# The last pair of a cross-attention on a score bank, the last norm in halves, and weighted rows turned batch by batch

## The diff under test

The last pair of each cross-attention accumulates on bank 3 in place of bank 6, and the pair before it is projected behind the last pair's sums; `headsT` has two buffers. The first norm of the FFN (batch 0) is turned and copied one step earlier. The last norm of batch 1 is split into two halves of two tiles (`LN_F1`, `LN_F1E`). The slots come from a function of their own, and the softmax of the probabilities is behind all dispatch rows. The dispatch of batch 1 has banks 2 and 3. The weighted rows are turned by batch, in the steps of `DPT_AT`, and combined in the steps of `COMB_AT` (`YT_AT` is [3, 5, 6, 8, 9]). Each tile of a norm gives its own semaphore count, and TensorE waits tile by tile. The fillers in the routing go from 12, 8, 4, 6 to 6, 4, 6.

```diff
 YT_AT = [-(-P * (k + 1) // CAP) + 1 for k in range(NY)]
-DPT_FROM = 2
+DPT_AT = {2: (0, 1), 3: (2, 3), 4: (4,), 5: (5, 6), 6: (7, 8), 7: (9,)}
+COMB_AT = (YT_AT, [max(6, it) for it in YT_AT])
 LEVELS = 8
...
-LN_X, LN_GLA, LN_X0, LN_F0, LN_ATT, LN_X1, LN_F1 = range(7)
+LN_X, LN_GLA, LN_X0, LN_F0, LN_ATT, LN_X1, LN_F1, LN_F1E = range(8)
 LN_AT = {kb: n for n, kb in enumerate([
     (LN_X, 0), (LN_X, 1), (LN_GLA, 0), (LN_GLA, 1), (LN_X0, 0), (LN_X0, 1), (LN_F0, 0), (LN_F0, 1),
-    (LN_ATT, 0), (LN_X1, 0), (LN_ATT, 1), (LN_X1, 1), (LN_F1, 0), (LN_F1, 1)])}
+    (LN_ATT, 0), (LN_X1, 0), (LN_ATT, 1), (LN_X1, 1), (LN_F1, 0), (LN_F1, 1), (LN_F1E, 1)])}
+def rows(k, b):
+
+    if b and k in (LN_F1, LN_F1E):
+        return b * TPB + (2 if k == LN_F1E else 0), 2
+    return b * TPB, TPB
+
+
 def norm_before(k, b):
+    k = LN_F1 if k == LN_F1E else k
     return max([n + 1 for (_, bb), n in LN_AT.items() if bb == b and n < LN_AT[k, b]], default=0)
+
+def pair_bank(p):
+
+    return 3 if p == NPAIR - 1 else 6
 UNITS = [(b, e) for b in range(B) for e in range(E0)]
...
 FILL_GLA = (10, 3, 4, 3, 4)
-FILL_ROUTING = (12, 8, 4, 6)
+FILL_ROUTING = (6, 4, 6)
 def program(nc, x, early, glamask, work, half, padmask, keymask, keyrows, ffn0, ffn1, out):
...
         rsum = sb("rsum", [P, 2 * P])
-        headsT = sb("headsT", [P, 2 * P])
+        headsT = sb("headsT", [P, 2, 2 * P])
         logits = sb("logits", [P, NT, E0])
...
             add_bias(1, 1)
-            for b in range(B):
-                pool.wait_ge(s.n_hi, b + 1)
-                pool.tensor_tensor(xlo[:, b, :], N[:, b * TPB:(b + 1) * TPB, :].rearrange("p j d -> p (j d)"),
-                                   xhi[:, b, :], ALU.subtract).then_inc(s.n_lo, 1)
+            for n, (b, t, m) in enumerate(((0, 0, TPB), (1, 0, 2), (1, 2, 2))):
+                pool.wait_ge(s.n_hi, n + 1)
+                pool.tensor_tensor(xlo[:, b, t * P:(t + m) * P], N[:, b * TPB + t:b * TPB + t + m, :].rearrange("p j d -> p (j d)"),
+                                   xhi[:, b, t * P:(t + m) * P], ALU.subtract).then_inc(s.n_lo, 1)
             pool.wait_ge(s.disp, NT)
+            pool.wait_ge(s.b_prob, B)
             pool.wait_ge(s.pv, 2 * NPAIR)
...
                 if i >= 2:
-                    act.wait_ge(s.normed, i - 1)
-                act.activation(logvar[:, :], moments[:, :, 1], ACT.Ln, bias=tiny[:, 0:1]).then_inc(s.logvar, 1)
+                    act.wait_ge(s.normed, TPB * (i - 1))
+                n = rows(k, b)[1]
+                act.activation(logvar[:, 0:n], moments[:, 0:n, 1], ACT.Ln, bias=tiny[:, 0:1]).then_inc(s.logvar, 1)
                 act.wait_ge(s.logvar, i + 1)
-                act.activation(rstd[:, :], logvar[:, :], ACT.Exp, scale=-0.5).then_inc(s.rstd, 1)
+                act.activation(rstd[:, 0:n], logvar[:, 0:n], ACT.Exp, scale=-0.5).then_inc(s.rstd, 1)
             def ln_out(k, b, scale=1.0):
...
                     act.copy(xhi[:, b, :], bank[7][:, :]).then_inc(s.x_hi, 1)
-                act.activation(seq(nT, b), bank[7][:, :], ACT.Copy, scale=scale).then_inc(s.nT, 1)
+                t, n = rows(k, b)
+                act.activation(nT[:, t * P:(t + n) * P], bank[7][:, 0:n * P], ACT.Copy, scale=scale).then_inc(s.nT, 1)
             act.wait_ge(s.setup, 1)
...
                 ln_out(LN_GLA, b, scale=ea("lnw"))
-            def norm_hi(b):
-
-                act.wait_ge(s.normed, LN_AT[LN_F1, b] + 1)
-                act.copy(xhi[:, b, :], N[:, b * TPB:(b + 1) * TPB, :].rearrange("p j d -> p (j d)")).then_inc(s.n_hi, 1)
+            def norm_hi(k, b):
+
+                act.wait_ge(s.normed, TPB * (LN_AT[k, b] + 1))
+                t, n = rows(k, b)
+                act.copy(xhi[:, b, (t % TPB) * P:(t % TPB + n) * P], N[:, t:t + n, :].rearrange("p j d -> p (j d)")).then_inc(s.n_hi, 1)
             def query(l, b):
...
                 act.wait_ge(s.pv, n + 1)
-                act.activation(logsum[:, :], bank[6][:, 2 * P:4 * P], ACT.Ln).then_inc(s.log_r, 1)
+                act.activation(logsum[:, :], bank[pair_bank(n % NPAIR)][:, 2 * P:4 * P], ACT.Ln).then_inc(s.log_r, 1)
                 act.wait_ge(s.log_r, n + 1)
...
                         turned_probs(l, i - 1, 1)
+                    if i == NT:
+                        ln_out(LN_F1 if l else LN_F0, 0)
                     if i >= 4 and i % 2 == 0:
...
                             ln_rstd(LN_F0, 0)
-                        if i == 8:
-                            ln_out(LN_F0, 0)
                     if l == 1:
...
                         if i == 8:
-                            ln_out(LN_F1, 0)
-                            norm_hi(0)
+                            norm_hi(LN_F1, 0)
                         if i == 9:
...
                     act.copy(xd[:, 4 * hf_:4 * hf_ + 4, b, :],
-                             bank[hf_][:, 0:4 * CAP].rearrange("p (e c) -> p e c", e=4)).then_inc(s.xd_ready, 1)
+                             bank[2 * b + hf_][:, 0:4 * CAP].rearrange("p (e c) -> p e c", e=4)).then_inc(s.xd_ready, 1)
             ln_rstd(LN_F1, 1)
-            norm_hi(1)
+            ln_rstd(LN_F1E, 1)
             ln_out(LN_F1, 1)
+            norm_hi(LN_F1, 1)
+            ln_out(LN_F1E, 1)
+            norm_hi(LN_F1E, 1)
             router_exp(1)
...
                 last.then_inc(s.h_act, 1)
-                k = it - DPT_FROM
-                for b in range(B if 0 <= k < NY else 0):
-                    act.wait_ge(s.dpT, B * k + b + 1)
-                    act.copy(dpT[:, b, k, :], bank[b][:, :]).then_inc(s.dpT_ready, 1)
+                for n in DPT_AT.get(it, ()):
+                    act.wait_ge(s.dpT, n + 1)
+                    act.copy(dpT[:, n // NY, n % NY, :], bank[n % 2][:, :]).then_inc(s.dpT_ready, 1)
         @block.vector
...
                 if i >= 2:
-                    dve.wait_ge(s.normed, i - 1)
-                for j in range(TPB):
-                    last = dve.bn_stats(stats[:, j, :], src[:, b * TPB + j, :])
+                    dve.wait_ge(s.normed, TPB * (i - 1))
+                t, n = rows(k, b)
+                for j in range(n):
+                    last = dve.bn_stats(stats[:, j, :], src[:, t + j, :])
                 last.then_inc(s.stats, 1)
                 dve.wait_ge(s.stats, i + 1)
-                for j in range(TPB):
+                for j in range(n):
                     last = dve.bn_aggr(moments[:, j, :], stats[:, j, :])
...
                     dve.wait_ge(s.turned, norm_before(k, b))
-                for j in range(TPB):
-                    last = dve.tensor_scalar(N[:, b * TPB + j, :], src[:, b * TPB + j, :], moments[:, j, 0:1],
-                                             rstd[:, j:j + 1], ALU.subtract, ALU.mult)
-                last.then_inc(s.normed, 1)
+                t, n = rows(k, b)
+                for j in range(n):
+                    dve.tensor_scalar(N[:, t + j, :], src[:, t + j, :], moments[:, j, 0:1],
+                                      rstd[:, j:j + 1], ALU.subtract, ALU.mult).then_inc(s.normed, TPB // n)
             def ln(k, b, src):
...
                                   ALU.mult).then_inc(s.b_prob, 1)
-                dve.wait_ge(s.b_prob, b + 1)
+
+            def slots_of(b):
+
+                tb = slice(b * TPB, (b + 1) * TPB)
                 dve.wait_ge(s.pos, b + 1)
...
                 dve.scalar_tensor_tensor(out=slot[:, tb, :], in0=selh[:, tb, :], scalar=-BIG,
-                                         in1=bank[5][:, 0:TPB * E1].rearrange("p (j e) -> p j e", j=TPB),
+                                         in1=bank[4][:, 0:TPB * E1].rearrange("p (j e) -> p j e", j=TPB),
                                          op0=ALU.mult, op1=ALU.add).then_inc(s.slot, 1)
...
                 dve.wait_ge(s.rsum_r, n + 1)
-                if n:
-                    dve.wait_ge(s.wo, n)
-                dve.tensor_tensor(headsT[:, :], bank[6][:, 0:2 * P], rsum[:, :], ALU.mult).then_inc(s.heads_r, 1)
+                if n >= 2:
+                    dve.wait_ge(s.wo, n - 1)
+                dve.tensor_tensor(headsT[:, n % 2, :], bank[pair_bank(p)][:, 0:2 * P], rsum[:, :], ALU.mult).then_inc(s.heads_r, 1)
             def residual(l, p):
...
                             ALU.subtract).then_inc(s.probs_ready, 1)
-                    if i >= 5 and i % 2:
+                    if 5 <= i < NT and i % 2:
                         residual(l, (i - 5) // 2)
...
                             chosen(0)
+                        residual(l, NPAIR - 2)
                         heads(l, NPAIR - 1)
...
             cross(1)
+            dve.wait_ge(s.x_res, 2 * NPAIR - 1)
+            ln_moments(LN_F1, 1, X)
+            slots_of(0)
             residual(1, NPAIR - 1)
             dve.wait_ge(s.x_res, 2 * NPAIR)
-            ln_moments(LN_F1, 1, X)
-            softmax_all(0)
+            ln_moments(LN_F1E, 1, X)
+            ln_norm(LN_F1, 1, X)
+            ln_norm(LN_F1E, 1, X)
             dispatch_rows(0, (0, 2))
-            ln_norm(LN_F1, 1, X)
```

(80 more changed lines are left out.)

## The program it belongs to

```python
# layer 0: gated linear attention, cross-attention, dense-computed FFN of 8 experts
# layer 1:
x = x + attn(layernorm(x))
x = x + xattn(layernorm(x), ctx)            # 16 heads, 77 keys
n = layernorm(x)                            # the last norm
probs = softmax(n @ Wr)                     # 8 experts
topk_probs, topk_experts = top_k(probs, 2)
pos = cumsum(onehot(topk_experts)) - onehot # position among the expert's tokens
keep = pos < 80
buf[e, b, pos] += n * keep                  # dispatch
h = relu(buf @ W1 + b1)                     # 128 -> 512
y = h @ W2 + b2
x = x + sum over k of y[e, b, pos] * keep * p   # combine
```

## Baseline

| | before |
|---|---|
| times of three runs | 321.93, 329.39, 331.22 us |
| profiled execution | 324.44 us, span 322.6 us |
| TensorE busy | 280.0 us (87%) |
| VectorE / ScalarE / GpSimd busy | 185.6 / 138.7 / 58.0 us |
| mean granted TensorE clock | 0.963 of full speed |
| chain of waits, by engine | PE 62%, DVE 13%, issue 10%, ACT 8%, POOL 4% |

### Profiler output for the unedited kernel

One profiled execution on the slowest core, in us unless ns is written; L12 is line 12 of the kernel. 1 busy time (PEld: TensorE's weight loads), 2 busy tenths in 40 slices (PEclk: granted clock), 3 DMA queues, 4 the chain that ended last, 5 costly groups with the idle time before them and its releaser, 6 DMA issues.

```text
span 322.6 us, 5391 instructions
## 1 busy us (share of the span) xinstructions
PE 280.0 (87%) x2077; PEld 217.5 (67%) x2082; DVE 185.6 (58%) x509; ACT 138.7 (43%) x255; POOL 58.0 (18%) x74
## 2 busy tenths in 40 slices
PE   7999978689996898999799997778799786869995
PEld 2599855266664587888678886456566455669994
DVE  4268996574773645666543547765576467523322
ACT  2833103247766463252633543474567711222420
POOL 4038961039000000100000001000100012380000
PEclk9999997979999999999899999998799999989999
DMA  7760008000000000000000006600000000000002
GB/s 235 283 267 0 3 9 251 2 2 0 2 3 0 2 0 0 2 1 2 0 0 2 0 3 260 261 2 0 0 2 2 0 2 1 2 0 0 2 1 67
DMA packets 4090, 13.48 MB, mean 42 GB/s; under 512 B 241, under 2 KB 2320, under 8 KB 3680
## 3 DMA queue, kind: packets, MB, share of 16 engines
q1 hardware_dynamic: 2832, 10.66, 8.6%
q0 software_dynamic: 1232, 2.47, 2.7%
HBM read 12.60 MB, written 0.52 MB: 41 GB/s over the span
## 4 chain that ended last, share of the span: by engine, by line
PE 62%; DVE 13%; issue 10%; ACT 8%; POOL 4%; DMA 2%; POOLq 0%; SPq 0%; DVEq 0%; ACTq 0%
PE banks L999 53%; PE banks L1218 5%; POOL region_c L358 3%; DVE rowmax L868 2%; DVE stats L617 2%; PE banks L1016 2%; DMA X<-in_x 2%; PE banks L1424 1%; DVE region_c L872 1%; DVE X L933 1%; ACT nT L382 1%; DVE N L632 1%; POOL xlo L352 1%; ACT region_c L442 1%; DVE amax L826 1%
## 5 line engine op out<-in xcount | busy, mean ns | idle before, releaser
L999 PE MATMUL banks<-region_a 128*128 128x128 f32 (+2 forms) x316 | 43.0, 288 | 0.5 <-DVE region_a L984 0.5
L999 PEld LDWEIGHTS banks<-region_a 128*128 128x128 f32 x316 | 39.7, 195 | 3.6 <-issue 0.8
L544 ACT ACTIVATE region_a<-banks 128x512 f32<-128x512 f32 x32 | 19.0, 597 | 46.4 <-PE banks L999 46.4
L923 DVE TENSOR_TENSOR region_a<-banks,region_a 128x512 f32<-128x512 f32 x32 | 21.7, 687 | 26.3 <-ACT region_a L544 26.1
L999 PEld LDWEIGHTS banks<-region_b,region_a 128*128 128x128 f32 x256 | 31.8, 197 | 3.5 <-issue 2.4
L1218 PE MATMUL banks<-early_sb,region_c 128*103 128x128 f32 (+1 forms) x192 | 31.2, 301 | 3.3 <-ACT region_c L442 2.0
L999 PE MATMUL banks<-region_b,region_a 128*128 128x128 f32 x256 | 32.4, 281 | 1.8 <-DVE X L933 1.8
L868 DVE TENSOR_REDUCE rowmax<-banks 128x16 f32<-128x1232 f32 x16 | 23.0, 1439 | 16.8 <-PE banks L999 16.7
L1218 PEld LDWEIGHTS banks<-early_sb,region_c 128*103 128x103 f32 (+1 forms) x192 | 25.1, 170 | 10.9 <-issue 4.2
L999 PE MATMUL banks<-xhi,whi 128*128 128x512 f32 x64 | 28.1, 439 | 1.4 <-DVE region_a L923 1.3
L999 PE MATMUL banks<-xlo,whi 128*128 128x512 f32 x64 | 25.5, 398 | 0.0
(11 more groups left out here) (166 smaller groups left out, 458.9 us busy)
## 6 DMA issues: line engine op xcount, KB each, us to landing
region_e<-in_ffn SPq DMA_DIRECT2D x1, 4096.0 KB, 12.8
region_b<-in_ffn SPq DMA_DIRECT2D x1, 3072.0 KB, 10.0
whi<-in_ffn POOLq DMA_DIRECT2D x1, 2048.0 KB, 8.9
work_sb<-in_work SPq DMA_DIRECT2D x1, 1257.0 KB, 9.6
X<-in_x SPq DMA_DIRECT2D x2, 256.0 KB, 4.1
region_a<-in_glamask SPq DMA_DIRECT2D x1, 512.0 KB, 7.2
out<-X SPq DMA_DIRECT2D x2, 256.0 KB, 2.4
early_sb<-in_early SPq DMA_DIRECT2D x1, 448.5 KB, 4.2
```

Of the source, the lines that this page charges most:

```text
L544: act.activation(gact[:, u % 2, :], bank[2 * (u % 2)][:, :], ACT.Silu).then_inc(s.act, 1)
L923: dve.tensor_tensor(hid[:, i % 2, c, :], bank[2 * (u % 2) + 1][:, :], gact[:, u % 2, :], ALU.mult).then_inc(s.hid, 1)
L999: return pe.matmul(o, lhsT=l, rhs=r, start=start, stop=stop, **kw)
```

## A guess before measuring

Engines waiting for each other in turn were taken to bound the changed places, with TensorE busy 87%. Terms of minus 3.2, 2.7, 0.6 and 1.5 sum to minus 8.0: 329.39 to 321.4, taken as 320.5 us, between 313.5 and 325.5.

## On the chip

Run time went down by 2.6%.

| | before | changed |
|---|---|---|
| median of 10 runs | 328.91 us | 316.07 us |
| lowest, highest | 321.93, 332.02 us | 313.31, 320.90 us |
| profiled execution | 324.44 us, span 322.6 us | 316.26 us, span 314.0 us |
| mean granted TensorE clock of the profiled execution | 0.963 | 0.960 |
| TensorE / VectorE / ScalarE / GpSimd busy | 280.0 / 185.6 / 138.7 / 58.0 us | 278.7 / 185.3 / 139.2 / 58.6 us |

The ratio of the changed kernel to the one before is 0.9744, with a 95% interval of 0.967 to 0.982. It is taken over those executions of each kernel that lie within 1.5% of its fastest, which is why it is nearer to 1 than the ratio of the medians (0.961, that is 12.8 us less). Of 328.91 us it is 8.4 us (5.9 to 10.9).

The account below looks back on a forecast made before the run.

Parts of the forecast that it names:

- The FFN: Last FFN, step 2: needs batch 0's rows alone, ready about when TensorE asks, instead of a 3.12 us wait; minus 2.7 us.
- The routing: Last residual to FFN start: norm ends near 266.3 instead of 269.0, router 3.5 us earlier; FFN start minus 3.2 us.
- The last pair's own bank: End of each cross-attention: last pair's weighted sums no longer wait for the pair before; minus 0.6 us, mostly layer 0.
- Norms per tile: TensorE's turning of norm tiles: three of four now overlap, some 0.4 us each for few norms; minus 1.5 us.
- The way to the other side: Routing: 16 fillers instead of 30 leave TensorE idler, clock falls, FFN's start slows, about 332 us; slower by over 2% 0.05.

## Review

### Why the prediction was right

The forecast was 8.0 us less, to 320.5, between 313.5 and 325.5. The measured median is 316.07 against 328.91, and the ratio to the kernel before is 0.9744 (0.967 to 0.982), which is 8.4 us of 328.91. The direction and the places were right, and each of the four terms came out larger than forecast. At equal clock (each kernel's mean time moved to a mean granted clock of 0.96, along the 2.8 us that go with 0.01 of it between executions of one kernel) the change is worth 10.0 us, and between the medians it is 12.8; that 8.4 lies so near to 8.0 is in part luck. What the medians show beyond the 10.0 may be the clock of the ten executions of the kernel before, whose mean is 328.2 us and whose clocks are not known; 26 others of it have a mean of 327.2.

**The main cause** is two stretches on the path behind the last cross-attention. The first runs from its last residual to the FFN's first expert matmul, and holds the last norm, the router, the tokens' slots and the dispatch. It takes 12.89 us in place of 16.68 (3.8 us). The second, from there to the end, takes 34.77 us in place of 39.28 (4.5 us), because TensorE no longer waits for rows that GpSimd has yet to make. With the batch-by-batch turning of these rows put into the old kernel by itself, the FFN took 34.77 us as well.

**The FFN, forecast 2.7, measured 4.5 in the trace.** It was said that TensorE waited 3.12 us for GpSimd's rows of batch 1, and that batch 0's would be ready just in time. The first is true (3.12 is what the weight loads waited, the matmuls waited 2.88). So is the second: GpSimd started at 276.19, had half of its 9.76 us done near 281.07, and TensorE turned the rows from 281.31. The wait itself is worth 3.1: the old kernel with the norms turned tile by tile and the old kernel with the last pair on its own bank both had it, with a full clock behind it, and took 37.85 and 37.86 us for the FFN, against 34.77 without it. The other 1.4 is a stretch at the lower clock that the forecast left out. In the trace of the kernel before, the granted clock stood at 0.50 from 289 to 292, right behind the wait, and sixteen expert matmuls took 3.34 us there and 2.34 in the changed kernel. That the wait brought it on isn't shown: with the same wait of 2.88 us those two kernels had 1.00 behind it, and had their slow stretch some 20 us earlier. The Trainium skill, "TensorE: Matmul & The Clock Gate", section "What's actually happening", lists two states for the gated clock, half and full rate; by the 0.50 and the 1.00 of these windows the trace agrees.

**The routing, from the last residual to the FFN, forecast 3.2, measured 3.8.** The norm was to end near 266.3 and ended at 266.09. The router was to come 3.5 earlier and came 3.7 earlier, counted from the last residual. The forecast then gave some back for a dispatch row placed between the router's result and the slots. Nothing was given back: from the router's result to the last dispatch row it took 6.86 us before and 6.68 after. VectorE's row took the place of a wait of 0.93 us for the tokens' positions, since TensorE now computes them ahead of two dispatch tiles: the slots come 0.67 behind the chosen experts in place of 1.46. The softmax, which left the stretch, had stood in front of that wait, not on the path. The parts, each put back by itself: the softmax and two dispatch tiles in front of the norm cost 3.35 us in the trace, of which at least 0.9 was a lower clock, and 1.7 between the times at equal clock; the norm in one piece costs 1.0; 12 and 8 fillers (matmuls whose result nobody reads) in front of the turn of the norm and the router in place of 6 and 4 cost 1.5. They overlap, so they are more than 3.8 together. The fillers were not in the sum, though in the kernel before, too, TensorE was still busy with them when the turned norm was ready at 270.36, and the router began at 271.29.

**The last pair's own bank, forecast 0.6, measured 1.2** with this part alone at equal clock. In proportion this term was the furthest off. It gave 0.3 in layer 1 and 0.8 to 1.0 in layer 0, where most was expected.

**Norms per tile (TensorE turns each tile of a norm as soon as it is there), forecast 1.5, measured 1.6** with this part alone at equal clock. Two turns on the path gave 0.33 to 0.35 us each, and the four norm tiles take 1.11 us as before.

**The sum.** Three parts alone (the FFN's turning, the norms per tile, the bank) are 3.0 + 1.6 + 1.2 = 5.8 us at a clock of 0.96, and the routing is 3.8 in the trace; together 9.6, and the change is 326.1 - 316.1 = 10.0 at that clock. The turn of the last norm is counted in both the 1.6 and the 3.8, and the regression behind these figures is not sharper than a few tenths of a us.

**The way to the other side**, a clock that falls for want of fillers, did not come. The changed kernel's mean clock is 0.958 against 0.956, its clock from 276 to 311 is 1.00, and with 24 fillers in the routing in place of 16 the mean clock was 0.961 and the kernel slower. What the forecast rightly feared is that the clock moves: between executions of the changed kernel it ran from 0.944 to 0.971, while the time went from 320.9 to 313.3.

GpSimd's part in the wait is its pace: 1.22 us for a product of 128x640 numbers, where VectorE takes 0.76 for a comparison of the same size. The Trainium skill, "GPSIMD Engine Reference", section "Engine selection", puts two-input elementwise work on GpSimd at about twice VectorE's time; the trace has 1.6 times.

### What to carry to other kernels

Where a slow producer serves two consumers in turn, order the consumer's steps so that the first ones need only the producer's first half: here it took out a wait of 3 us and moved none onto a later step. On an engine that several chains share, put what the path waits for (here the norm) ahead of what only must be done some time, and look at what stands between two links of the path rather than at the engine's busy share. When pricing a wait of TensorE, look at the granted clock just behind it, and compare kernels at equal mean clock, or stage by stage between two rows of the same trace.

### What the runs showed of the hardware

- Most of the spread of one kernel's times goes with the clock: 0.01 of mean granted clock with 2.8 us of some 320, over the eight kernels; the changed kernel's span was 311.1 us at 0.971 and 318.8 at 0.944.
- A stretch at the lower clock does not follow a given gap of TensorE each time. Behind the same wait of 2.88 us it came in one trace (0.50) and not in two others (1.00), where it had come some 20 us earlier, in the fillers.
- An own semaphore count for each of four VectorE instructions in a row costs nothing that shows: 1.11 us for the four, with or without.
